# All loads on one queue, gu pieces regrouped, filler products on TensorE, and new orders of steps

**Trace summary.** The page is one execution under the profiler, slowest core; times in us unless marked ns, Lnnn a source line. Parts: engine busy times, 40 slices in busy tenths (PEclk is TensorE's granted clock), DMA queues, the critical chain, the costliest instruction groups (busy, mean ns, idle before and its releaser), DMA issues.

```text
span 267.8 us, 4441 instructions; the slowest of 8 cores (259.6 to 267.8 us)
## 1 busy us (share of the span) xinstructions
PE 205.8 (77%) x1664; PEld 168.1 (63%) x1674; DVE 166.5 (62%) x469; ACT 115.2 (43%) x245; POOL 84.7 (32%) x102
## 2 busy tenths in 40 slices
PE   1791291375799699999999999994985777995974
PEld 1790150353566366899998999994973356672752
DVE  3010507988568846757685548548648899587563
ACT  2000074360664266332333345797496348450320
POOL 9311569377111321001200010008207416546120
PEclk9999997557999899999999999999797799798995
DMA  6996121142021000000000000000000000000001
GB/s 119 282 320 221 46 81 39 42 114 83 2 78 42 0 0 2 1 2 0 2 0 2 1 2 1 0 2 0 2 0 1 0 2 0 2 1 0 2 0 39
DMA packets 6757, 10.31 MB, mean 38 GB/s; under 512 B 464, under 2 KB 5968, under 8 KB 6608
## 3 DMA queue, kind: packets, MB, share of 16 engines
q1 hardware_dynamic: 2240, 5.70, 7.1%
q10 hardware_dynamic: 4496, 4.33, 5.8%
HBM read 9.77 MB, written 0.26 MB: 37 GB/s over the span
## 4 chain that ended last, share of the span: by engine, by line
PE 47%; DVE 28%; ACT 7%; DMA 7%; issue 6%; POOL 4%; ACTq 0%; DVEq 0%; POOLq 0%
PE bank L900 9%; DMA ratio<-in_gu 6%; PE bank L878 5%; PE bank L879 4%; PE bank L880 4%; PE bank L779 3%; DVE negmax L1185 3%; DVE q_t L1130 2%; PE bank L1006 2%; DVE probs L1349 2%; PE bank L671 2%; DVE xn L1028 2%; DVE probs L1345 2%; DVE hidden L1292 2%; PE bank L691 2%
## 5 line engine op out<-in xcount | busy, mean ns | idle before, releaser
L878 PE MATMUL bank<-tt_hi,gu_hi 128*128 128x256 f32 x128 | 41.6, 325 | 1.5 <-DVE hidden L1292 1.4
L608 ACT ACTIVATE silu_g<-bank 128x256 f32<-128x256 f32 x64 | 24.4, 386 | 40.2 <-PE bank L880 37.0
L900 PE MATMUL bank<-w_down,hidden 128*128 128x128 f32 x256 | 37.4, 280 | 0.4 <-DVE h L1319 0.2
L1292 DVE TENSOR_TENSOR hidden<-silu_g,bank 128x256 f32<-128x256 f32 x64 | 26.2, 415 | 17.7 <-ACT silu_g L608 17.6
L879 PE MATMUL bank<-tt_lo,gu_hi 128*128 128x256 f32 x128 | 36.2, 282 | 0.0
L880 PE MATMUL bank<-tt_hi,gu_lo 128*128 128x256 f32 x128 | 36.0, 282 | 0.0
L900 PEld LDWEIGHTS bank<-w_down,hidden 128*128 128x128 f32 x256 | 33.6, 195 | 1.0 <-issue 0.4
L1006 PE MATMUL bank<-halves 128*128 128x256 bf16 x193 | 28.3, 289 | 2.9 <-DVE x_in L1307 1.6
L469 POOL TENSOR_TENSOR gu_lo<-ratio,gu_hi 128x512 fp32r<-128x512 f32 x16 | 20.4, 1280 | 29.6 <-ACT gu_hi L615 29.6
L388 POOL TENSOR_SCALAR vareps<-meanvar 128x2 f32<-128x2 f32 x12 | 3.3, 276 | 78.3 <-DVE meanvar L1021 78.2
L878 PEld LDWEIGHTS bank<-tt_hi,gu_hi 128*128 128x128 f32 x128 | 24.7, 193 | 2.8 <-DVE hidden L1292 2.6
(11 more groups left out here) (207 smaller groups left out, 425.4 us busy)
## 6 DMA issues: line engine op xcount, KB each, us to landing
ratio<-in_gu ACTq DMA_DIRECT2D x16, 256.0 KB, 3.1
w_down<-in_L_ffn_down_proj SPq DMA_DIRECT2D x1, 2048.0 KB, 21.6
probs<-in_wd SPq DMA_DIRECT2D x3, 512.0 KB, 8.4
ratio<-in_wmod SPq DMA_DIRECT2D x1, 640.0 KB, 13.7
late<-in_late SPq DMA_DIRECT2D x1, 622.0 KB, 16.2
x_in<-in_L_attn_x SPq DMA_DIRECT2D x2, 128.0 KB, 7.1
out<-x_a SPq DMA_DIRECT2D x2, 128.0 KB, 1.8
ratio<-in_wmod ACTq DMA_DIRECT2D x1, 128.0 KB, 3.3
```

The lines of the kernel that those rows point to most:

```text
L608: act.activation(silu_g[:, c % 2, :], GU[i][c % len(GU[i])][:, 0:T], ACT.Silu).then_inc(silu_done.of(i), 1)
L878: pe.matmul(dst, gu_hi[:, n, c, :], tt_hi[i][:, :], start=True, stop=False, skip_group_check=True)
L900: last = pe.matmul(BOUT[:, t * P:(t + 1) * P], hidden[:, (i * NCH + c) % HIDDEN, t * P:(t + 1) * P], w_down[:, c, :], start=k == 0 and t = ...
L1292: dve.tensor_tensor(hidden[:, (i * NCH + c) % HIDDEN, :], silu_g[:, c % 2, :], GU[i][c % len(GU[i])][:, T:2 * T], ALU.mult).then_inc(hidde ...
```

**Timings so far.**

| what | before |
|---|---|
| time, median of 3 runs | 272.61 us (267.43 to 278.96) |
| span of the profiled execution, slowest core | 267.8 us |
| spans of the 8 cores | 259.6 to 267.8 us |
| TensorE busy | 205.8 us (77%) |
| VectorE busy | 166.5 us (62%) |
| ScalarE / GpSimd busy | 115.2 / 84.7 us (43% / 32%) |
| DMA moved | 10.31 MB, 6757 packets, 5968 of them under 2 KB |
| mean granted TensorE clock, slowest core | 0.912 |

**Computes.**

```
mod = silu(c) @ wmod                        # six rows: sa, ca, ga, sb, cb, gb
ga, gb = sign * max(|g|, 0.25)
h = layernorm(x) * (1 + ca) + sa
x = x + ga * attention(h)                   # 16 heads of 8, T = 256, C = 128, causal
h = layernorm(x) * (1 + cb) + sb
x = x + gb * ffn(h)
```

**Change tried.** All loads move to SyncE's queue in a new order; a new small pack `first` (c and u2) is split off `early`; `wmod`, `wd3` and `gu` are laid out anew in HBM, so that a gu piece is one run of 2 KB per partition where it was two of 1 KB; reloads of gu pieces are issued by SyncE after its waits. TensorE runs 24 products of zeros (`WARM`) at its start. The modulation columns' product stands behind the first third of the weight products. The orders of steps of all four compute engines are replaced; the number of V letters goes from 194 to 393, and the last 93 letters of the new TensorE order are V, where one was.

```diff
--- before.py
+++ after.py
...
 
 BURST = (RING, 2)
 AHEAD = 4
+WARM = 24
 
 
 LAG = (2, 3)
 HIDDEN = max(LAG) + 2
 
 
-EARLY = (("identf", P), ("c_t", 2 * B), ("u2", 3 * 2 * 12), ("position", NT), ("rope", 2 * NT * DE))
+FIRST = (("c_t", 2 * B), ("u2", 3 * 2 * 12))
+EARLY = (("identf", P), ("position", NT), ("rope", 2 * NT * DE))
 HALVES = (("identb", P), ("maskb", 2 * P), ("selb", H))
 LATE = (("slope", H), ("w_qkv1", 3 * P), ("w_o0", P), ("w_mix", P), ("w_gate", NE), ("lncol", 4), ("before", NE * NE),
         ("before4", NR * NR), ("w_o1", P), ("w_ffn1", FFN1), ("bp_row", PROJ), ("w_up1", P), ("simt", PROJ),
...
 
 
 TENSOR_ORDER = (
-    "PPPCAPDBKPPABPAABBAAAAAAAAAAAAPAAAAPBBABAAAABAAAAAABABAABBABABABBAABBBABABBBBBBBBABBABBBBBABBAAKKBBK"
-    "KKKKKKKKBKKKKKKKBKKKKKKKKKKKKKKKKBKBKKKKKKKBKBBKKKKKKKKKKKKKKKKKKKKKKKKKKKKKKKKKCKKCCKKKKKKKKKCCKCKC"
-    "KKKKCKKCKKCKCKKCKCKKKKKKKKKKKCCKKKKKKKCKCCKKKCKCKKCKKVVKVVVVVVVVVVDVVVDVDVVVVCVVVVVVVVVVDDDDVVVCVDVV"
-    "DVDVVDDVVVDVVVVVCCVVVVVVVVVVVVVVVVVVVVVVVVVVVDDVVDVVCVVDVVVVVVVVVVVVVVVVVVVVDDVVVVVVDDCVVVVVVVVVVVVV"
-    "VVVVVVVVVVVVVVVVVVVVVVDVVVVDVVVVVVVCDDCVVVVDCDCVVVVVVVVVVVVVVVVVVVVVVDVVVDVVDVVVDCVCVVVVVVDDCDV"
+    "PPPPPAAAAPBBPBBPAAAAAAAAAAAAAAAAABBAAAPABBAAABBAABBABAABBAAABABBABBAABABBBBBBBBBABABBBBABAKKBKBKBKKK"
+    "KKKKBKKKKKKKKBKKKKKKKKKKKKKKKKBKKKKKKKKKBKKKKKKBKKBKKKKKKKKKKKKKKKKKKKKKKKKKKKKKCCKKCKKKKKCKKKKKKKKK"
+    "KKKKKKCKKKKCCKKKKKCKKKKCKKKKCKCKKKKCKCKKKCVVVVVVVVVVVVVVVVVVVVVVVDDVVVVVVVVVVVVVVVVVVVDVDVVVVVVVVCCC"
+    "VVVVVCVVVVVVCVVCVVVVVVVCVVVVVVVCVVDVVVVVVVDVVVVVVVDVVVVVVVVVVVVVDVVVVVVVVVVVVVVVVVVVVDDVVVVVVVVVDCDV"
+    "VVVVDCVVVVVVVVDVVVCVVVVVVVVVVVCVVVVVVVDDVVDVVVVVDVVVCCVVDDVVVVDVVVVVVVVVVVCVVVDVVVVVVVVVVCVVVVCVVVVV"
+    "VVVVVVVVVVDVCDDVDVVVVVVVVDVVDVVVVVVVVVVVVVVVVVVVVVVVVVVVVVDVDVVVVDVVVVDVVVVVVVCVVVVVVCVVVDVVVVVDVVVV"
+    "VVVVVVVVVVVVVVVVVVVVVVVVVVVVVVVVVVVVVVVVVVVVVVVVVVVVVVVVVVVVVVVVVVVVVVVVVVVVVVVVVVVVVVVVV"
 )
 VECTOR_ORDER = (
-    "ACBKADPAPPBBPABPPPPAAAABABABAAAAABBBBBBAAABAAAAAAAPPAPAAABACAABBDBABBBBBABBAAABABBBABABABAAAAAAAAABA"
...
+    "PPAAAPAPPBBBBPAAAAAPAAAAAABBBAABABAAAABAABAAABAAAABABBPPBPBCCBBBBBBABBABBABBAAABBBAAAAAAAAAAAABAAAAA"
...
 )
 SCALAR_ORDER = (
-    "BDGKPAPGGGCGPBGAGGPPPAAGBBGAGGABGAGGGGGGGGGBAGBAAAAAAGGAAGAAAGGGAGGABBBBBBBABBBBBBAKKKAKKKAKBKKKKKKK"
...
+    "PPAAAAGGGBBPBABGAPAGBPAGGBAGAABGAAAGAGAGAGAAAABBBBBBBBAGBBBABBKKKKKGAKKKKKBKKKKKKKKKBKGKGKKKKKBKKKKK"
...
 )
 GPSIMD_ORDER = (
-    "GDABCPPBGGAGPPGPPGPGPGGPPPGGPGGGGAGGAAGBBBCCCCACCCCCCBDCCCCCCCCCDDDDDDDDDDDDDDDDDDCCDDCD"
+    "PPAABBGGGPGPPPPGPPPPGGGGGGGAGAGAGBBGGBCCDDCCCCCCCCCCCCCCCCCCDDDDDDDDDDCDDDDDDDDCDD"
 )
 
 
...
             return [sb(f"{name}_{i}", shape, dt) for i in range(B)]
 
 
+        first_at, n_first = columns(FIRST)
         early_at, n_early = columns(EARLY)
         halves_at, n_halves = columns(HALVES)
         late_at, n_late = columns(LATE)
-        early, halves, late = sb("early", [P, n_early]), sb("halves", [P, n_halves], BF16), sb("late", [P, n_late])
+        opening, early = sb("opening", [P, n_first]), sb("early", [P, n_early])
+        halves, late = sb("halves", [P, n_halves], BF16), sb("late", [P, n_late])
         identf, position = early[:, early_at["identf"]], early[:, early_at["position"]]
-        c_t = early[:, early_at["c_t"]].rearrange("p (l b) -> p l b", l=2)
-        u2 = early[:, early_at["u2"]].rearrange("p (n h d) -> p n h d", n=3, h=2)
+        c_t = opening[:, first_at["c_t"]].rearrange("p (l b) -> p l b", l=2)
+        u2 = opening[:, first_at["u2"]].rearrange("p (n h d) -> p n h d", n=3, h=2)
         rope = early[:, early_at["rope"]].rearrange("p (k t d) -> p k t d", k=2, t=NT)
         identb, selb = halves[:, halves_at["identb"]], halves[:, halves_at["selb"]]
         maskb = halves[:, halves_at["maskb"]].rearrange("p (k q) -> p k q", k=2)
...
         negmax = each("negmax", [P, NT, H])
         negmax_r = each("negmax_r", [P, NT, H])
         max_stack = [h2[i][:, 0, :].bitcast(BF16).rearrange("p (t c) -> p t c", t=NT) for i in range(B)]
+        blank = h2[0][:, 0, :].bitcast(BF16)
         den = each("den", [P, NT, H])
         y_nt = each("y_nt", [P, T])
         max_t = [y_nt[i][:, 0:P].bitcast(BF16) for i in range(B)]
...
         SIMN = bank[4][0:PROJ, 0:NR]
 
 
-        loads = {n: sem("ld_" + n) for n in ("early", "late", "mod", "mod_rest", "wd30", "wd31", "wd32", "gu0", "gu1",
+        loads = {n: sem("ld_" + n) for n in ("first", "early", "late", "mod", "mod_rest", "wd30", "wd31", "wd32", "gu0", "gu1",
                                            "gu2", "down")}
         prep = {n: sem("prep_" + n) for n in (
-            "silu", "temp", "exptemp", "u2", "simss", "siminv", "modcols_pe", "modcols", "rows_pe", "rows",
+            "silu", "temp", "u2", "simss", "siminv", "modcols_pe", "modcols", "rows_pe", "rows",
             "weff_pe", "wqkv0", "wqkv1", "cleared", "hi", "lo", "simt", "simn_pe", "simn", "slopes",
             "rows_act", "dve", "pool")}
 
...
                 sp.dma_start(x_in[i][:, :, :], a["L0_attn_x"][i].rearrange("(n p) c -> p n c", p=P))\
                   .then_inc(x_loaded.of(i), 16)
 
+            def load_wd(n):
+                sp.dma_start(wd3[:, n, :, :], a["wd3"][n]).then_inc(loads[f"wd3{n}"], 16)
+
+            def load_piece(k):
+                sp.dma_start(stage[:, k % NSTAGE, :, :, :], a["gu"][k]).then_inc(loads[f"gu{k % NSTAGE}"], 16)
+
+            sp.dma_start(opening[:, :], a["first"]).then_inc(loads["first"], 16)
+            load_wd(0)
+            load_x(0)
+            sp.dma_start(wmod_flat[:, 0:2 * P], a["wmod_a"]).then_inc(loads["mod"], 16)
             sp.dma_start(early[:, :], a["early"]).then_inc(loads["early"], 16)
-            load_x(0)
-            for n in range(3):
-                sp.dma_start(wd3[:, n, :, :], a["wd3"][:, n, :, :]).then_inc(loads[f"wd3{n}"], 16)
+            load_wd(1)
+            load_wd(2)
+            sp.dma_start(halves[:, :], a["halves"].bitcast(BF16)).then_inc(loads["late"], 16)
             load_x(1)
-            sp.dma_start(wmod_flat[:, 2 * P:], a["wmod"].rearrange("p l c -> p (l c)")[:, 2 * P:])\
-              .then_inc(loads["mod_rest"], 16)
-            sp.dma_start(halves[:, :], a["halves"].bitcast(BF16)).then_inc(loads["late"], 16)
             sp.dma_start(late[:, :], a["late"]).then_inc(loads["late"], 16)
+            sp.dma_start(wmod_flat[:, 2 * P:], a["wmod_b"]).then_inc(loads["mod_rest"], 16)
+            for k in range(NSTAGE):
+                load_piece(k)
             sp.dma_start(w_down[:, :, :], a["L0_ffn_down_proj"]).then_inc(loads["down"], 16)
+            for k in range(NSTAGE, NQ):
+                sp.wait_ge(prep["hi"], k - NSTAGE + 1)
+                sp.wait_ge(prep["lo"], k - NSTAGE + 1)
+                load_piece(k)
             for i in range(B):
                 sp.wait_ge(*x_out_ready(i, 1))
                 sp.dma_start(out[i].rearrange("(n p) c -> p n c", p=P), x_out[i][:, :, :])\
...
 
         def pool_prepare(pool):
 
+            pool.memset(blank, 0.0)
             pool.memset(minus_half[:, :], -0.5).then_inc(prep["pool"], 1)
             for i in range(B):
                 pool.memset(stack[i][:, :, :, :].bitcast(F32), 0.0)
-                pool.memset(max_stack[i], 0.0)
+                if i:
+                    pool.memset(max_stack[i], 0.0)
                 pool.memset(q_t[i][:, :, :, :].bitcast(F32), 0.0)
                 pool.memset(v_aug[i][:, :, :, :], 0.0).then_inc(prep["pool"], 1)
                 pool.wait_ge(prep["pool"], i + 2)
...
                 act.wait_ge(loads[f"gu{k % NSTAGE}"], 16 * (k // NSTAGE + 1))
                 act.activation(gu_hi[:, :, k * PIECE:(k + 1) * PIECE, :], stage[:, k % NSTAGE, :, :, :], ACT.Copy)\
                     .then_inc(prep["hi"], 1)
-                if 1 <= k <= NQ - NSTAGE:
-                    yield
-
-                    act.wait_ge(prep["hi"], k)
-                    act.wait_ge(prep["lo"], k)
-                    act_load_piece(act, k - 1 + NSTAGE)
-
-        def act_load_piece(act, k):
-
-            act.dma_start(stage[:, k % NSTAGE, :, :, :], a["gu"][:, :, k * PIECE:(k + 1) * PIECE, :])\
-               .then_inc(loads[f"gu{k % NSTAGE}"], 16)
 
         def act_prepare(act):
 
-            act.dma_start(wmod[:, 0, 0:2 * P], a["wmod"][:, 0, 0:2 * P]).then_inc(loads["mod"], 16)
-            yield
-            act.wait_ge(loads["early"], 16)
+            yield
+            act.wait_ge(loads["first"], 16)
             act.activation(silu_c[:, :, :], c_t, ACT.Silu).then_inc(prep["silu"], 1)
-            for k in range(NSTAGE):
-                act_load_piece(act, k)
             for i in range(B):
                 yield
                 act.wait_ge(prep["rows_pe"], i + 1)
...
                 act.activation(rows[:, i, CB0, :], row0[:, 2, :], ACT.Identity, bias=1.0).then_inc(prep["rows_act"], 1)
             yield
             act.wait_ge(prep["temp"], 1)
```

(52 more changed lines are left out.)

**Predicted.** The prediction took the front, up to the first attention product, and the end behind the last real product to set the length where the change acts: 267.8 - 18 + 7 + 2 - 1 = 258 us, range 248 to 268.

**Outcome.** Faster: a run takes 4.0% less time than it did.

The changed kernel takes 257.47 us (median of 4 runs, 256.65 to 258.87). The kernel before took 267.43 to 278.96 us in four runs. The ratio of after to before is 0.9604, with a 95% interval of 0.9523 to 0.9685: about 4% faster.

A forecast was written before the change was run, and what follows sets the result against it.

The forecast's parts named there:

- The front, 18 us: Before the first attention product: norm steps ahead of gu pieces start it near 17 instead of 37.58 us; 18 us gained.
- expected loss of 2.5 us to a crowded VectorE: Gu conversions and row preparation fall where VectorE is dense, so of the 20.5 us gained in front 18 are kept.
- The loads: At the start: some 1.9 MB up to the third down weight, first landing near 5, last near 11 us, at 220 GB/s.
- The end, 7 us lost: Behind TensorE's last real step: 93 fillers need 10.5 us where 3.2 us were spent on the store; 7 us lost.
- The added fillers between real steps, 2 us lost: Between TensorE's real steps: another 107 fillers, 12 us of TensorE, mostly in waits; 2 us charged.
- the clock, 1 us won: On TensorE: a higher granted clock than the last stage's 0.86 may return 1 us.

**Why the prediction was right, and which of its steps was not.**

The prediction was 258 us with a range of 248 to 268, and the kernel takes 257.5. The main cause of the gain is the new orders of steps on all engines, taken together. As the trace shows it, in the first 40 us they let the first sequence's attention go ahead of the expert weights' splitting, of the modulation products and of the second sequence. With the new orders and the old loads the kernel took 259.3 us; with the new loads and small first pack under the old orders it took 270.2, no faster than before. The real work ends 18.3 us earlier (mean of the cores); without the new loads it ends 15.5 us earlier. The end returns some 7 us through fillers that nothing waits for.

Some of the agreement is luck. The sum starts from the span of 267.8 us and so forecasts a span, and the span came out at 254.9, 3 us under the 258. The time of an execution is not its span: it lies 1.7 to 1.8 us above the longest span of the cores, in the kernel before too (267.0 us with a longest span of 265.3). The 3 us are made up of the last real product, which moved by 20.2 us where 18 were counted, and of 1 us charged for the fillers between real steps and the clock, which did not come.

**The front, 18 us: size right, mechanism only in part.** The prediction took one chain (loads, 48 weight products, attention product), expected the attention product near 17 us instead of 37.58, and carried that gain to the end, less 2.5 us. On the slowest core the product moved to 18.70 and the last real product by 20.2 us, so the sum looks confirmed. But 37.58 was the latest of eight cores; their mean moved from 32.1 to 18.2, which is 14 us, and another 4 us came behind the product, which no term named. And the step that failed is "The change puts the norm steps ahead of the gu pieces, so the chain becomes" that short one. Moving just those steps, on GpSimd, ScalarE and TensorE, did bring the product forward by 12 us, and the real work ended only 4.4 us earlier, with a time of 265.2 us. The next wait took it back: TensorE's 32 transposes of the first sequence's q and k started at 41.2 us where they had started at 44.5 (means of the cores), and on the slowest core they waited 10.45 us for VectorE. With VectorE's letters moved as well they started at 39.0 us and waited for ScalarE (265.9 us). In the changed kernel, with all four strings new, they start at 30.7 us, and with the old loads under these strings at 33.1. The expected loss of 2.5 us to a crowded VectorE did not come; VectorE is busy 9.78 of the 10 us from 30 to 40, where it was busy 3.07, with the same work done earlier.

**The loads.** The prediction's estimate had the first weights at 5 us and the attention product near 17; on the slowest core the weight products could start at 6.74 and the attention product at 18.70. The loads' own share was not separated, and it is small: 1.8 us of time, with ranges that overlap, and at most 2.8 at the last real product. The page "DMA: Bandwidth & Descriptors" of the Trainium skill (section "Queues, rings and completion order") says that each DMA engine takes turns between the queues that have work for it. The traces are in keeping with it: in the kernel before, the first gu piece on ScalarE's queue was issued at 3.88 us and waited for until 19.15, while both queues together moved 303 GB/s; with everything on one queue in order, the last of the 48 weight products starts at 16.6 us (mean of the cores), with the old loads under the same orders at 19.1. What the trace does not bear out is that this mattered much.

**The end, 7 us lost: right.** With one filler instead of 93 behind the last real product the kernel took 249.4 us, 8.1 less in time and 6.8 in span. The term was (93 x 0.114) - 3.2, read off the string of letters and one row of the timeline.

**The added fillers between real steps, 2 us lost, and the clock, 1 us won: together too much.** With 200 of these fillers in place of 300 (and one at the end in both) the time stayed (249.65 and 249.38 us), though the granted clock between 178 and 230 us fell from 1.00 to 0.93. So the two terms together are worth nothing that can be measured, where the prediction had 1 us lost; the run cannot tell a cost and a gain that cancel from two that are nought. The granted clock of the last stage did rise with the change, from 0.86 to 1.00. The 24 products of zeros at the start left the time as it was (256.9 us without them). What all fillers together are worth was not tried.

What stays open: how much of the orders' 15.5 us lies in which string. Two partial moves each handed the wait to the next engine, so the strings cannot be priced one by one in this way. That the gain lies ahead of the experts is plain, though: from the first expert product to the last real product the kernel before needs 157.9 us and the changed one 157.0 (the experts' stretch got 8.5 us shorter and the stretch behind it 7.6 us longer).

**What to carry to other kernels.**

Where every engine has one stream in a fixed order, an early wait taken off the chain is worth only the distance to the next one, and here that next one was each time on another engine: follow one tile (here the stack and k_t of the first sequence) through all engines before pricing a reordering. Look at what stands behind the last useful instruction of each engine: 93 fillers there cost 7 us of 257, and the string of letters shows them without a profile. And take such distances as a mean over the cores: the slowest core of the kernel before was also the one whose gu pieces came latest (it took up its second gu piece at 26.1 us, the other seven at 18.5 to 24.4), and its attention product moved by 19 us where the mean moved by 14.

**What the runs showed of the hardware.**

The clock column of the early rows can't be taken at its word. In the kernel before, the stretch from 10 to 20 us reads 1.00, yet its weight products start (18.7 - 8.7) / 47 = 0.21 us apart, as they do in the changed kernel under 0.50 (7.02 us for 32); under 1.00 and straight behind the products of zeros they took 1.97 / 16 = 0.12 us each. So TensorE ran these products at its lower level (1.2 GHz) in the kernel before. The changed kernel shows the same ahead of any weight: its 24 products of zeros take 4.86 us, 0.20 us each on average, while the column reads 1.00, and products of the same shape take 0.11 us each under 1.00 at the end (10.33 us for 93). The column shows the fall behind the first weight products, but not the rise before them. That 1.00 stands where nothing had been recorded yet is a reading of the rows and was not tested. The Trainium skill's page "TensorE: Matmul & The Clock Gate" (section "Part 1: The HAM clock gate") says that the throttled state is the default and that activity releases it. By that rule the engine starts at the lower level, and the durations here agree with it where the column does not.
